# GpSimd normalises half A's pieces in attention, and attention's first turn and projections run inside the first layer's last two groups

## What was changed

Three things move. First, batch 0's norm, turn and four projections run as side work between the pieces of the first layer's groups 8 to 11, with two PSUM banks in turn for the projections, together with the statistics of quarters 0 and 1. For this, GpSimd adds quarter 0's results back while its last four gathers are issued. Second, `prepare` goes from ScalarE (four activations and one GpSimd subtraction for each piece) to GpSimd (four operations for each piece, one behind each of the head pairs 3 to 6). Third, in the last batch GpSimd issues 5 scatters instead of 8 between its masks, and two subtractions of low parts and three scatters come after them.

```diff
                         p1_low_rows(g, n, HALF_C + k // CHUNK_T)
                 g.wait_ge(S("sorted_zero1"), 16 * GROUPS_T)
             else:
-                for k in range(HALF_T // 2, HALF_T):
+                p1_low_rows(g, n, HALF_C)
+                p1_low_rows(g, n, HALF_C + 1)
+                for k in range(5, HALF_T):
                     f0_scatter(g, n, k)
-                ln_pool(g, s, PARTS - 1)
+                    if k == 9:
+                        ln_pool(g, s, PARTS - 1)
                 p1_low_rows(g, n, CHUNKS - 2)
                 p1_low_rows(g, n, CHUNKS - 1)
             g.wait_ge(S("p1_rl"), p1(n, CHUNKS - 1))
                 g.wait_ge(S(f"f0_scatter{half}"), 16 * HALF_T * (n + 1))
             for k in range(HALF_T):
                 f0_gather(g, n, k)
-            for quarter in range(2):
-                for piece in range(PART_T // 2):
-                    f0_add(g, n, quarter, piece)
+                if k >= HALF_T - PART_T // 2:
+                    f0_add(g, n, 0, k - (HALF_T - PART_T // 2))
+            for piece in range(PART_T // 2):
+                f0_add(g, n, 1, piece)
             if s + 1 < len(stages):
                 ln_pool(g, s + 1, 0)
                 ln_pool(g, s + 1, 1)
...
+                    side_pe(pe, n, g, k)
...
+                    side_act(act, n, g, k)
...
+                    side_dve(v, n, g, k)
...
+            side_dve(v, n, last, 0)
...
-        def at_steps(eng, project, step, finish):
-
-            project(0, 0)
+        def at_steps(step, finish):
+
             for b in range(BATCH):
                 step(b, b % 2, b + 1 < BATCH, b > 0, b > 1)
             finish(BATCH - 1, 1)
 
         PREPARE_FROM, WINDOW_FROM, PIECES = 6, 7, BATCH // 2
-        WINDOW_AT, PREPARE_AT = 3, 5
+        WINDOW_AT, PREPARE_AT, SCATTERS_INSIDE = 3, 3, 5
...
-                pe.wait_ge(S("ea_lo"), i + 1)
+                pe.wait_ge(S("ea_pool"), 4 * i + 4)
...
-            def first(b, p):
-                turn(b)
-                for j in range(4):
-                    project(b, j)
...
-            def prepare(i):
-                act.wait_ge(S("ea_nmr"), i // (PIECES // 2) + 1)
-                if i > 1:
-
-                    act.wait_ge(S("ea_lo"), i - 1)
-                for k in (2 * i, 2 * i + 1):
-                    act.activation(xn[:, 1, k % 4, :], X[:, k, :], ACT.Identity, bias=nmr[:, k:k + 1], scale=rstd[:, k:k + 1])
-                for k in (2 * i, 2 * i + 1):
-                    ins = act.activation(rows[:, k, 0:P], X[:, k, :], ACT.Identity, bias=nmr[:, k:k + 1], scale=rstd[:, k:k + 1])
-                ins.then_inc(S("ea_xn"), 1)
...
-                    i = prepared(b, h)
-                    if i is not None:
-                        prepare(i)
...
-            quarter(0)
-            ln_ready(v, s, 0)
-            loaded(v, "neg_qlo", "neg_klo", "bo0")
...
-                elif prepared(b + 1, h - 1) is not None:
-                    i = prepared(b + 1, h - 1)
-                    g.wait_ge(S("ea_xn"), i + 1)
-                    g.tensor_tensor(rows[:, 2 * i:2 * i + 2, P:2 * P], xn[:, 1, 2 * (i % 2):2 * (i % 2) + 2, :], rows[:, 2 * i:2 * i + 2, 0:P],
-                                    ALU.subtract).then_inc(S("ea_lo"), 1)
-                elif b == BATCH - 1:
+                elif 0 <= b + 1 - PREPARE_FROM < PIECES and PREPARE_AT <= h < PREPARE_AT + 4:
+                    prepare(b + 1 - PREPARE_FROM, h - PREPARE_AT)
+                elif b == BATCH - 1 and h < SCATTERS_INSIDE:
                     if h == 0:
                         g.wait_ge(S("f0_pos"), 3)
-                        g.wait_ge(S("ea_lo"), PIECES)
+                        g.wait_ge(S("ea_pool"), 4 * PIECES)
                     f0_scatter(g, 1, h)
-                    if h in (4, 6):
-                        p1_low_rows(g, 1, HALF_C + (h - 4) // 2)
+
+            def prepare(i, part):
+                tiles = slice(2 * i, 2 * i + 2)
+                x2, hi2, lo2 = xn[:, 1, 0:2, :], rows[:, tiles, 0:P], rows[:, tiles, P:2 * P]
+
+                def wide(a):
+                    return a[:, tiles].unsqueeze(2).broadcast_to([P, 2, P])
+
+                if part == 0:
+                    g.wait_ge(S("ea_nmr"), i // (PIECES // 2) + 1)
+                if i or part:
+                    g.wait_ge(S("ea_pool"), 4 * i + part)
+                if part == 0:
+                    g.tensor_tensor(x2, X[:, tiles, :], wide(rstd), ALU.mult).then_inc(S("ea_pool"), 1)
+                elif part == 1:
+                    g.tensor_tensor(hi2, x2, wide(nmr), ALU.add).then_inc(S("ea_pool"), 1)
+                elif part == 2:
+                    g.tensor_tensor(x2, x2, wide(nmr), ALU.add).then_inc(S("ea_pool"), 1)
+                else:
+                    g.tensor_tensor(lo2, x2, hi2, ALU.subtract).then_inc(S("ea_pool"), 1)
...
+        def start_bank(j):
+            return 1 - j % 2
+        def start_turn(pe):
+            pe.wait_ge(S("at_xn"), 1)
+            for k in range(BATCH_T):
+                ins = pe.transpose(PS[:, 0, k * P:(k + 1) * P], xn[:, 0, k, :], ident[:, :])
+            ins.then_inc(S("at_xT"), 1)
+        def start_project(pe, j):
+            if j == 0:
+                split_ready(pe, "wqk", "bqk2")
+                loaded(pe, "ones16")
+                pe.wait_ge(S("at_xl"), 1)
+            elif j > 1:
+                pe.wait_ge(S("at_qk"), j - 1)
+            for i in range(2):
+                ps = PS[:, start_bank(j), i * SEQ:(i + 1) * SEQ]
+                w = slice((2 * QK_ORDER[j] + i) * P, (2 * QK_ORDER[j] + i + 1) * P)
+                pe.matmul(ps, hi["wqk"][:, w], xh, start=True, stop=False)
+                pe.matmul(ps, hi["wqk"][:, w], xl, start=False, stop=False)
+                pe.matmul(ps, lo["wqk"][:, w], xh, start=False, stop=False)
+                ins = pe.matmul(ps, rows2["bqk2"][:, w], const16["ones16"][:, :], start=False, stop=True)
+            ins.then_inc(S("at_qk_ps"), 1)
+        def start_high(act):
+            act.wait_ge(S("at_xT"), 1)
+            act.activation(xh, PS[:, 0, 0:SEQ], ACT.Copy).then_inc(S("at_xh"), 1)
+        def start_qk_high(act, j):
+            act.wait_ge(S("at_qk_ps"), j + 1)
+            act.activation(qk_hi[:, j, :], PS[:, start_bank(j), :], ACT.Copy).then_inc(S("at_qkh"), 1)
+        def start_norm(v, b):
+            normalise(v, xn[:, 0], b * BATCH_T, BATCH_T).then_inc(S("at_xn"), 1)
+        def start_low(v):
+            v.wait_ge(S("at_xh"), 1)
+            v.tensor_tensor(xl, PS[:, 0, 0:SEQ], xh, ALU.subtract).then_inc(S("at_xl"), 1)
+        def start_qk(v, j):
+            v.wait_ge(S("at_qkh"), j + 1)
+            q = QK_ORDER[j]
+            v.scalar_tensor_tensor(QKr[:, 0, 2 * q:2 * q + 2, :], qk_hi[:, j, :].rearrange("p (u q) -> p u q", u=2),
+                                   plain["neg_qlo" if q < 2 else "neg_klo"][:, :],
+                                   PS[:, start_bank(j), :].rearrange("p (u q) -> p u q", u=2), ALU.mult, ALU.add).then_inc(S("at_qk"), 1)
+        def side_pe(pe, n, g, k):
+            if n == 0:
+                if (g, k) == (10, 0):
+                    start_turn(pe)
+                elif (g, k) == (10, 3):
+                    start_project(pe, 0)
+                elif g == 11 and k < 3:
+                    start_project(pe, k + 1)
+        def side_act(act, n, g, k):
+            if n == 0:
+                if (g, k) == (10, 1):
+                    start_high(act)
+                elif g == 11:
+                    start_qk_high(act, k)
+        def side_dve(v, n, g, k):
+            if n == 0:
+                if (g, k) == (8, 3):
+                    f0_stats_dve(v, 0, 0, 0)
+                elif (g, k) == (9, 3):
+                    ln_ready(v, 1, 0)
+                    start_norm(v, 0)
+                elif (g, k) == (10, 2):
+                    start_low(v)
+                elif g == 11:
+                    loaded(v, "neg_qlo", "neg_klo", "bo0")
+                    for j in range(4):
+                        start_qk(v, j)
+                        if j == 0:
+                            start_norm(v, 1)
+                    f0_stats_dve(v, 0, 0, 1)
 
         plan, seen, firsts = [], {}, 0
         for kind in stages:
```

More of the change, by code:

```diff
@@ L1300, in macaron @@
         PREPARE_FROM, WINDOW_FROM, PIECES = 6, 7, BATCH // 2
-        WINDOW_AT, PREPARE_AT = 3, 5
+        WINDOW_AT, PREPARE_AT, SCATTERS_INSIDE = 3, 3, 5
         def window(b, h):
             return b - WINDOW_FROM if h == WINDOW_AT and 0 <= b - WINDOW_FROM < PIECES else None
-        def prepared(b, h):
-            return b - PREPARE_FROM if h == PREPARE_AT and 0 <= b - PREPARE_FROM < PIECES else None
         def piece_x(i, part):
@@ L1383, in scores @@
                 if h in (0, 4):
-                    pe.wait_ge(S("at_qk"), b * 4 + (2 if h == 0 else 4))
+                    pe.wait_ge(S("at_qk"), b * 4 + (2 if h == 0 and b else 4))
                 if not (is_first(b) and h < 2):
@@ L1545, in finish @@
```

(10 more changed lines are left out.)

## The computation

```python
x = x + 0.5 * top1_experts(layernorm(x))     # 8 experts, 128 -> 512 -> 128, gelu
x = x + attention(layernorm(x))              # 16 heads, causal softmax, then @ W_o.T + b_o
x = x + 0.5 * top1_experts(layernorm(x))
...                                          # top-6 experts of 40, linear attention, top-6 experts
```

## The kernel as it stood

| what | value |
|---|---|
| median time of 3 executions | 1354.09 us (1354.0 to 1354.96) |
| profiled execution: its own time, and its span | 1357.48 us, 1355.7 us |
| mean granted TensorE clock, share of full | 0.949 |
| busy in the span: TensorE, VectorE, ScalarE, GpSimd | 1152.2, 1021.1, 710.8, 678.7 us |
| first layer's last group hands its outputs over | 200.3 us |
| attention's first maximum | 226.6 us |
| granted clock, 209 to 226 us and 363 to 503 us by its windows | 0.50 and 1.00 |

### One profiled run, no edit

One profiled execution on the slowest core, in us unless ns is written; L12 is line 12 of the kernel. 1 busy time (PEld: TensorE's weight loads), 2 busy tenths in 40 slices (PEclk: granted clock), 3 DMA queues, 4 the chain that ended last, 5 costly groups with the idle time before them and its releaser, 6 DMA issues.

```text
span 1355.7 us, 27551 instructions
## 1 busy us (share of the span) xinstructions
PE 1152.2 (85%) x9496; PEld 685.6 (51%) x9496; DVE 1021.1 (75%) x2476; ACT 710.8 (52%) x1248; POOL 678.7 (50%) x825
## 2 busy tenths in 40 slices
PE   1169985888988888749995889999999999999998
PEld 1157763555655555437773335444554445545443
DVE  6755655787877878355555988888988988888885
ACT  3233442554666665323333556757667576666665
POOL 5750331653433333551151985656665566565664
PEclk9999995898999999559997999999999999999999
DMA  8232320000000000024121633423433334434354
GB/s 252 93 110 64 89 70 1 24 10 2 2 1 1 2 2 1 20 76 116 33 57 43 143 117 106 120 103 108 119 118 111 109 110 121 109 114 114 131 137 107
DMA packets 90753, 107.35 MB, mean 79 GB/s; under 512 B 13806, under 2 KB 54512, under 8 KB 89980
## 3 DMA queue, kind: packets, MB, share of 16 engines
q1 hardware_dynamic: 85944, 93.51, 23.7%
q0 software_dynamic: 4096, 8.40, 2.3%
q10 hardware_dynamic: 580, 3.68, 0.9%
HBM read 88.76 MB, written 16.78 MB: 78 GB/s over the span
## 4 chain that ended last, share of the span: by engine, by line
PE 55%; DVE 24%; issue 9%; ACT 6%; POOL 5%; SPq 0%; DMA 0%; POOLq 0%; DVEq 0%; ACTq 0%
PE PS L1129 5%; PE PS L1131 5%; PE PS L1130 5%; PE PS L639 3%; PE PS L627 3%; DVE R L1268 2%; PE PS L1152 2%; PE PS L1154 2%; PE PS L1153 2%; PE PS L623 2%; DVE R L1666 2%; PE PS L1459 2%; PE PS L629 2%; PE PS L641 2%; DVE PS L1256 2%
## 5 line engine op out<-in xcount | busy, mean ns | idle before, releaser
L1209 POOL TENSOR_TENSOR R<-R 128x512 f16<-128x512 f32 x256 | 297.0, 1161 | 209.1 <-ACT R L1194 208.6
L1194 ACT ACTIVATE R<-R 128x512 f16<-128x512 f32 x256 | 160.6, 627 | 152.5 <-DVE R L1268 151.6
L1256 DVE SCALAR_TENSOR_TENSOR PS<-PS,R 128x512 f32<-128x512 f32 x256 | 177.1, 692 | 69.9 <-PE PS L1131 47.7
L1268 DVE TENSOR_TENSOR R<-PS,R 128x512 f32<-128x512 f32 x256 | 174.3, 681 | 8.1 <-POOL R L1209 5.0
L1188 ACT ACTIVATE R<-PS 128x512 f32<-128x512 f32 x256 | 150.5, 588 | 54.8 <-PE PS L1131 53.2
L1570 ACT ACTIVATE R<-PS 128x768 f32<-128x768 f32 x128 | 103.4, 808 | 51.1 <-PE PS L1429 49.3
L694 ACT ACTIVATE R<-PS 128x512 f32<-128x512 f32 x96 | 57.3, 597 | 134.1 <-PE PS L629 120.6
L538 POOL DMA_INDIRECT R<-sorted_y,pos x64 | 63.3, 989 | 126.4 <-DMA sorted_y<-R 112.1
L1819 POOL TENSOR_TENSOR carrier<-minus_half 128x1 f32<-128x1 f32 x128 | 26.8, 209 | 192.2 <-ACT R L1570 191.7
L1129 PE MATMUL PS<-XH,wu_hi 128*128 128x512 f16 x256 | 97.7, 382 | 21.4 <-DVE R L1268 21.1
L735 DVE CAST R<-R 128x512 f16<-128x512 f32 x96 | 43.4, 452 | 95.5 <-PE PS L641 88.5
(11 more groups left out here) (308 smaller groups left out, 3191.7 us busy)
## 6 DMA issues: line engine op xcount, KB each, us to landing
R<-routed SPq DMA_DIRECT2D x512, 128.0 KB, 3.0
R<-sorted_x SPq DMA_DIRECT2D x12, 512.0 KB, 5.5
sorted_y<-R SPq DMA_DIRECT2D x24, 256.0 KB, 2.3
R<-in_w SPq DMA_DIRECT2D x2, 2048.0 KB, 8.2
sorted_x<-zeros SPq DMA_DIRECT2D x12, 256.0 KB, 4.8
X<-in_x SPq DMA_DIRECT2D x4, 512.0 KB, 5.0
out<-X SPq DMA_DIRECT2D x8, 256.0 KB, 3.1
sorted_x<-R,pos POOLq DMA_INDIRECT x64, 2.2
```

The source lines that it names most:

```text
L1194: act.activation(h_hi[:, (u - 1) % H_BUF, :], t2[:, (u - 1) % 2, :], ACT.Copy).then_inc(S("f1_hi"), 1)
L1209: g.tensor_tensor(h_lo[:, u % H_BUF, :], t2[:, u % 2, :], h_hi[:, u % H_BUF, :], ALU.subtract).then_inc(S("f1_lo"), 1)
L1256: v.scalar_tensor_tensor(PS[:, 2 + b, :], PS[:, 2 + b, :], INV_A, gate[:, u % G_BUF, :], ALU.mult, ALU.mult)\
L1268: v.tensor_tensor(t2[:, b, :], PS[:, 2 + b, :], w_rows[:, u % W_BUF, :], ALU.mult).then_inc(S("f1_t2"), 1)
```

## A guess before measuring

The prediction took one serial chain to set the time between the first layer and attention. Its terms summed as 1354.1 - 16 - 5 - 3 = 1330 us, range 1320 to 1342 us.

## On the chip

| | before | after |
|---|---|---|
| median time, 6 executions each | 1354.87 us | 1363.76 us (1360.49 to 1369.14) |
| profiled execution: its time, its span | 1357.48, 1355.7 us | 1360.49, 1358.7 us |
| mean granted clock, 363 to 503 us | 1.00 | 0.87 |

A forecast was written before the change was run, and what follows sets the result against it.

The forecast's parts named there:

- The early start of attention: Between first layer and attention: all of the 26.3 us serial chain but the set-up goes under the last groups, saving 16 us.
- What was forecast to stay: Before the first maximum: set-up, quarter 1's statistics, four projections and a wait for VectorE's weight split, 10 us together.
- Moving the normalising to GpSimd: Steady batches: ends TensorE's waits behind ScalarE's normalising activations, at most 8 us over eight pieces, 5 us counted.
- TensorE's wait of 1.0 us for the exponential: Steady batches: six waits behind ScalarE's normalising activations, 5.8 us in all, nearly 1.0 us a batch.
- The later scatters: Last batch: a scatter of 0.98 us and a subtraction of 1.17 us move behind the masks, saving 3 us.
- The rival named in the forecast: Steady batches: GpSimd operations of 2.8 us delay 32 masks by 1 us each, giving about 1367 us; chance of slower 0.04.

## Afterwards

### Why the prediction was wrong

The main cause of the slowdown: GpSimd's fourth operation for each piece, a subtraction of 0.67 us, began just ahead of VectorE's normalisation of the batch after next, and VectorE stood still until that subtraction and the mask behind it were through. The normalisation took 1.43 us instead of 0.59, TensorE idled 1.1 to 1.4 us in each of these batches for the maxima, and its granted clock fell from 1.00 to 0.50 behind that, in six of the eight. From the keys of the first batch to those of the last the profiled execution took 20.5 us more, which used up all that the rest of the change had gained. With VectorE's normalisation alone moved away, and GpSimd's program untouched, the kernel took 1335.49 us instead of 1363.76.

Point by point:

- **The early start of attention was forecast to save 16 us: right in mechanism, and close in size.** The first maximum starts 16.8 us earlier (209.75 against 226.56 us), of which 14.7 us are left when batch 0's keys are copied. What was forecast to stay did stay: the set-up with its table loads, quarter 1's statistics, the last projections and the wait for the weight split. The first maximum now comes 9.5 us behind the 200.28 us at which the last outputs were handed over before; 10 were counted. With the normalising put back on ScalarE, so that only the early start and the later scatters were left of the change, the kernel took 1340.15 us against 1356.19 before; these 16.0 us hold both parts, for which 19 were forecast.
- **Moving the normalising to GpSimd was forecast to save 5 us in the steady batches: wrong in sign.** This is the step that failed. It cost 23.6 us: with the normalising back on ScalarE, and all else of the change kept, the kernel took 1340.15 us instead of 1363.76. TensorE's wait of 1.0 us for the exponential did vanish, as forecast. But the step counted GpSimd's idle time as free, and asked only what the four operations do to GpSimd's own masks. They ran beside VectorE, which was busy for 15.5 of every 20 us before, and one of them landed on an operation that the batch's scores stand behind. In one batch of 25.0 us, against 20.1 us with the operations one head pair earlier, the longer wait accounts for 0.95 us (1.44 against 0.49) and the gathering matmuls at half clock for 1.45 us (3.38 against 1.93); the remaining 2.5 us lie behind these matmuls, where two more windows of 4 us show a clock of 0.50 and 0.69.
- **Where the collision was avoided, the step was only oversized.** With the four operations one head pair earlier the kernel took 1338.55 us, and with the normalising on ScalarE 1340.15; their intervals overlap. By the traces of the former most batches take 20.1 instead of 20.4 us, some 2 us over eight, which one batch of 22.3 us at a fallen clock used up again. With VectorE's normalisation moved instead a batch takes 19.9 us, some 4 us over eight; how much of that comes from the normalising on GpSimd, and how much from the new place of VectorE's own operation, no run tells.
- **The later scatters were forecast to save 3 us: right in mechanism, and the total of 2.4 us is close partly by luck.** From the last keys to the last mask the time fell from 23.2 to 20.1 us, which is the forecast's own term. Two that it did not have partly cancel. The last gathering by token took 2.0 instead of 3.7 us, at a clock of 1.00 instead of 0.50, so that up to the layernorm's last power 35.6 us became 30.7. From there to the second expert layer's first projection 20.2 us became 22.6, since two subtractions of GpSimd now overlap VectorE's routing, where a comparison of 0.29 us took 2.70.
- **The rival named in the forecast, operations of 2.8 us that hold back the masks, did not happen.** They took 0.61 to 0.67 us, and GpSimd still waited 83.7 us in 41 waits, 2.0 us each. The slower side came through VectorE, which the forecast did not price; that this rival's 1367 us lies close to the measured time is chance.

The collision behaves as an exclusive hold in most places. VectorE's two normalising operations, 0.3 us each, ended 1.43 us after their start, when the subtraction and the mask behind it were over (484.27 us + 0.67, then up to 485.67). In the kernel before, the normalisation was the first to start, and took 0.59 us; there GpSimd's mask, 0.34 us behind it, took 0.75 us instead of 0.64.
The Trainium skill, page "SBUF — State Buffer", section "Who interferes with whom", states this as a rule: VectorE and GpSimd share one pair of ports, the one that starts first has it for its whole instruction, and the other is blocked; a `tensor_scalar` in a fast mode and an operation with two inputs in SBUF are both affected. The trace agrees for the normalisation (1.43 against 0.59 us) and the second part of the maxima (0.53 against 0.23), where GpSimd had started first. The comparison in the routing was held too (2.70 against 0.29), but it had started at 592.70 us, ahead of GpSimd's first subtraction at 592.96, and still ended only behind the second: here the recorded starts do not fit the rule of who goes first, and the cause of that stays open. In which mode the normalisation ran, no run shows.

That the clock falls because of the idle stretch is read from which runs and batches show both, and is not shown by an experiment that changes the wait and holds the clock. In the changed kernel and in the one with a further GpSimd subtraction at the same place, the clock fell in 11 of 12 batches with a wait of 1.4 to 1.6 us for the maxima, and in 2 of 4 with 1.1 us. With GpSimd's operations one head pair earlier it fell in 1 of 8 batches with a wait of 0.5 us. So a long wait goes with a fall nearly always, but a fall does not need one. The one batch of the changed kernel that waited 1.44 us and kept its clock tells what the wait is worth without a fall: 21.3 us, 0.9 more than the 20.4 before. The seven batches numbered 7 to 13 took 22.3 us more together; at 0.9 us each the waits make some 6 us of that, and the low clock behind them the other 16. This is an estimate, as it rests on a single batch. The change does not introduce such falls: from 226 to 346 us, in the batches ahead of this work, the mean clock was 0.88 before and 0.91 after.

### What to carry to other kernels

Idle time of GpSimd is not free time for VectorE's neighbours: before work is moved there, look in the timeline at what VectorE does in those very microseconds, and put the operation beside reductions of PSUM (0.67 to 0.68 us in every kernel here, with GpSimd at work beside them or not) instead of beside a copy, a normalisation or an operation with both inputs in SBUF. Price the moved work by the place it lands in, not only by its length: the same 0.7 us operation cost 29 us behind one head pair and nothing behind another. Where TensorE runs with little slack, ask of every new wait whether its clock will hold, since the price of a lost microsecond can be several.

### What the runs showed of the hardware that was not expected

An idle stretch of 1.44 us of TensorE inside a batch was followed by three windows of 4 us at a mean granted clock of 0.53, 0.50 and 0.69, while the wait of 1.0 us in each batch of the kernel before went with a clock of 1.00 over seven batches in a row. No length of a wait parts the two cleanly: one batch kept its clock behind 1.44 us, and one in another run lost it behind 0.49 us. The changed kernel also spread more from execution to execution, 1360.5 to 1369.1 us with mean clocks of 0.945 to 0.939, the longer time always with the lower clock or the same one.
